# Another order of the pieces inside an expert, tables one expert further ahead, and another order at the end of the shared part

**Profile.** How to read it: one execution, slowest core, us unless ns; L and a number is a source line. 1 busy time by engine, 2 the same in 40 slices (tenths; PEclk the granted TensorE clock), 3 DMA queues, 4 the chain that set the end, 5 groups by cost and what they waited for, 6 DMA issues and landing times.

```text
span 1012.6 us, 15845 instructions
## 1 busy us (share of the span) xinstructions
PE 982.0 (97%) x5534; PEld 870.0 (86%) x5534; DVE 712.8 (70%) x1446; ACT 551.0 (54%) x1024; POOL 439.1 (43%) x414
## 2 busy tenths in 40 slices
PE   7899999999989999999999999999999999999994
PEld 4688788788878888899999999999999989889894
DVE  6766556356678877777777778778878777777651
ACT  4763353353223666666565656666665555655652
POOL 2202002002012656556665655666565665565432
PEclk9999999999999999999999999999999999999998
DMA  9301200101116588777878777887877777778743
GB/s 311 113 1 39 89 19 22 63 1 63 51 59 198 150 196 190 159 164 190 182 172 171 179 184 171 189 184 174 179 182 172 196 170 202 173 192 175 207 100 47
DMA packets 81697, 143.75 MB, mean 142 GB/s; under 512 B 7720, under 2 KB 42792, under 8 KB 81616
## 3 DMA queue, kind: packets, MB, share of 16 engines
q0 software_dynamic: 23264, 53.90, 29.7%
q1 hardware_dynamic: 57776, 87.77, 27.5%
q10 hardware_dynamic: 576, 1.05, 0.3%
HBM read 107.94 MB, written 34.75 MB: 141 GB/s over the span
## 4 chain that ended last, share of the span: by engine, by line
PE 83%; DVE 9%; ACT 4%; issue 3%; DMA 1%; POOL 0%; DVEq 0%; POOLq 0%; ACTq 0%
PE bank L1655 22%; PE bank L1656 22%; PE bank L1657 22%; PE bank L1975 4%; PE bank L1922 4%; PE bank L1675 2%; PE bank L1832 1%; PE bank L2001 1%; PE bank L2000 1%; DVE e_full L1100 1%; ACT e_full L720 1%; PE bank L1754 1%; ACT ehT L995 1%; DVE stats L1132 1%; DMA ctx_sb<-in_ctx 1%
## 5 line engine op out<-in xcount | busy, mean ns | idle before, releaser
L618 POOL DMA_INDIRECT out<-ys,add_idx x115 | 272.0, 2365 | 193.0 <-ACT ys L962 167.7
L1655 PE MATMUL bank<-eT,e_full 128*128 128x384 f32 (+11 forms) x512 | 177.9, 348 | 0.0
L1657 PE MATMUL bank<-eT,e_full 128*128 128x384 f32 (+11 forms) x512 | 175.4, 343 | 0.0
L1656 PE MATMUL bank<-eT,e_full 128*128 128x384 f32 (+11 forms) x512 | 175.4, 343 | 0.0
L600 POOL DMA_INDIRECT eg<-xn_rows,idx x96 | 105.1, 1095 | 48.4 <-POOL idx L595 21.4
L1655 PE MATMUL bank<-e_down,ehT 128*128 128x512 f32 (+1 forms) x288 | 113.5, 394 | 1.9 <-DVE ehT L1584 1.9
L1656 PE MATMUL bank<-e_down,ehT 128*128 128x512 f32 (+1 forms) x288 | 112.7, 391 | 0.0
L1657 PE MATMUL bank<-e_down,ehT 128*128 128x512 f32 (+1 forms) x288 | 112.4, 390 | 0.0
L1656 PEld LDWEIGHTS bank<-eT,e_full 128*128 128x128 f32 x512 | 96.4, 188 | 2.2
L1655 PEld LDWEIGHTS bank<-eT,e_full 128*128 128x128 f32 x512 | 96.2, 188 | 2.3
L1657 PEld LDWEIGHTS bank<-eT,e_full 128*128 128x128 f32 x512 | 96.2, 188 | 1.1
(11 more groups left out here) (245 smaller groups left out, 2256.5 us busy)
## 6 DMA issues: line engine op xcount, KB each, us to landing
raw<-in_L_ffn_w_gate SPq DMA_DIRECT2D x32, 704.0 KB, 6.0
raw<-in_L_ffn_w_up SPq DMA_DIRECT2D x32, 704.0 KB, 4.4
raw<-in_L_ffn_w_down SPq DMA_DIRECT2D x32, 512.0 KB, 4.7
raw<-in_L_ffn_w_down SPq DMA_DIRECT2D x32, 192.0 KB, 5.0
out<-x_sb SPq DMA_DIRECT2D x16, 256.0 KB, 2.0
xn_rows<-xn SPq DMA_DIRECT2D x14, 256.0 KB, 2.0
x_sb<-in_x SPq DMA_DIRECT2D x3, 1024.0 KB, 9.8
ctx_sb<-in_ctx SPq DMA_DIRECT2D x4, 512.0 KB, 3.9
```

The lines of the kernel that those rows point to most:

```text
L618: pool.indirect_dma_start(out=out_rows, in_=ys[j][0:rows, :], in_offset=None, out_offset=bass.IndirectOffsetOnAxis(ap=add_of(q, j)[0:rows, ...
L1655: pe.matmul(ps, lhs[0], rhs[0], start=start, stop=False)
L1656: pe.matmul(ps, lhs[0], rhs[1], start=False, stop=False)
L1657: return pe.matmul(ps, lhs[1], rhs[0], start=False, stop=stop)
```

**Starting point.**

| what | before |
|---|---|
| time, median of 3 runs | 1013.56 us (1011.84 to 1013.94) |
| time of the profiled execution | 1014.35 us |
| its span | 1012.6 us |
| PE busy | 982.0 us (97%) |
| DVE busy | 712.8 us (70%) |
| ACT busy | 551.0 us (54%) |
| POOL busy | 439.1 us (43%) |
| PE in the chain that ended last | 83% |
| granted PE clock, mean | 0.993 |

**Task.**

```python
def _moe_block(x2d, wg_router, w_gate, w_up, w_down, ws_gate, ws_up, ws_down):   # T=2048, D=512
    scores = jax.nn.softmax(x2d @ wg_router.T, axis=-1)                          # E=32 experts
    topk_w, topk_idx = jax.lax.top_k(scores, 6)
    topk_w = topk_w / (jnp.sum(topk_w, axis=-1, keepdims=True) + 1e-20)
    ...
    g = jnp.einsum('ecd,edf->ecf', xe, w_gate)                                   # F=352
    u = jnp.einsum('ecd,edf->ecf', xe, w_up)
    ye = jnp.einsum('ecf,efd->ecd', jax.nn.silu(g) * u, w_down)
    ...
    sh = jax.nn.silu(x2d @ ws_gate) * (x2d @ ws_up) @ ws_down                    # 704 wide
    return y + sh

x = x + jnp.tanh(g_xattn[0]) * attention(_layernorm(x), ctx_1024, Wq, bq, Wk, bk)   # 4 batches of 512 rows
x = x + jnp.tanh(g_ffn[0]) * moe(_layernorm(x), ...)
```

**Change tried.** Inside an expert the third tile comes first: rest, pair, T0, T1 on PE, and ACT and DVE follow in that order. The down product takes its chunks in the order third tile, T0, T1, so T1's chunk is the last. T0 uses banks 2 and 3 and T1 banks 0 and 1 (it was the other way about; pair and rest stay in 0 and 1). The tables are filled for expert e+4 and their values made for expert e+5, one expert further ahead. In the shared part of the last batch the routing weights are chosen first, the experts are ordered after the rows are placed, each shared product stands ahead of the table values, and the test for rows beyond the experts' tiles goes to the end. At the start, ACT issues the loads of x only once the first memset is done, and PE runs six instead of seven filling matmuls.

```diff
-        GU_BANK = [(0, 1), (2, 3)]
+        GU_BANK = [(2, 3), (0, 1)]
...
         def _(act):
+            act.wait_ge(dense_ready, 1)
             for lt in range(LT):
                 act.dma_start(x_sb[:, lt, :], ...).then_inc(x_tile_in[lt], 16)
...
                 def body(n, blocks):                     # ACT
-                    silu(0, n)
+                    copy_rest(n)
+                    silu_rest(n)
+                    silu_pair(n)
                     if left:
                         eT_hi_part(e + 1, 1 - q, 0)
                         eT_hi_part(e + 1, 1 - q, 1)
-                    h_hi(0, n)
+                    h_hi(2, n)
                     weights(GATE)
-                    silu(1, n)
+                    silu(0, n)
                     ...
+                    h_hi(0, n)
+                    weights(UP)
+                    silu(1, n)
                     h_hi(1, n)
-                    weights(UP)
-                    copy_rest(n)
-                    silu_rest(n)
-                    silu_pair(n)
-                    h_hi(2, n)
                     weights(DOWN)
...
             best_last(3)
             choose_mask(last)
+            choose_weights(last)
             shared_h(last, 0)
             shared_h_lo(last, 0)
-            order_experts()
             place()
             shared_h(last, 1)
+            order_experts()
             shared_h_lo(last, 1)
-            choose_weights(last)
+            shared_h(last, 2)
             dve.wait_ge(routed, B)
             table_values(0, 0)
-            shared_h(last, 2)
             shared_h_lo(last, 2)
+            shared_h(last, 3)
             table_values(1, 1)
-            shared_h(last, 3)
             shared_h_lo(last, 3)
             shared_h(last, 4)
             finish_tables(0)
...
             table_values(3, 1)
+            rows_beyond()
...
                 def next_values():
-                    if e + 4 < E:
-                        table_values(e + 4, q)
+                    if e == 0:
+                        table_values(4, 0)
+                    if e + 5 < E:
+                        table_values(e + 5, 1 - q)

                 def body(n):                             # DVE
-                    make_eh(0, n)
+                    add_rest(n)
+                    make_rest(n)
+                    make_pair(n)
                     if left:
                         eT_lo_part(e + 1, 1 - q, 0)
                         eT_lo_part(e + 1, 1 - q, 1)
-                    h_lo(0, n)
+                    h_lo(2, n)
                     weights(GATE)
-                    if left == 2 and q == 0 and e:
-                        finish_tables(i + 1)
-                    make_eh(1, n)
+                    make_eh(0, n)
                     ...
+                    h_lo(0, n)
+                    if q and e < E - 4:
+                        finish_tables(i + 2)
+                    make_eh(1, n)
                     h_lo(1, n)
                     if e == 0:
                         finish_tables(1)
-                    add_rest(n)
-                    make_rest(n)
-                    make_pair(n)
-                    h_lo(2, n)
                     weights(UP)
                     weights(DOWN)
                     next_values()
...
-            keep_clock(7)
+            keep_clock(6)
...
                 def body(n, blocks):                     # PE
-                    gate_up_T(0, n)
-                    if 0 < e < E - 3:
-                        fill_table(e + 3, 1 - q, i + 1 + q)
+                    gate_up_rest(n)
+                    gate_up_pair(n)
                     if left:
                         turn_e(e + 1, 0)
                         turn_e(e + 1, 1)
+                    gate_up_T(0, n)
+                    if e == 1:
+                        fill_table(4, 0, 2)
+                        fill_table(5, 1, 2)
+                    elif 1 < e < E - 4:
+                        fill_table(e + 4, q, i + 2)
+                    if left:
+                        turn_e(e + 1, 2)
+                        ...
                     gate_up_T(1, n)
                     ...
-                    gate_up_rest(n)
-                    gate_up_pair(n)
...
-                            down_T(j, range(KF - 1))
+                            down_T(j, (KF - 1, 0))
                         for j in range(blocks):
-                            down_T(j, (KF - 1,), 1 if j < blocks - 1 else BLK - j)
+                            down_T(j, (1,), 1 if j < blocks - 1 else BLK - j)
```

More of the change, by code:

```diff
@@ L971, in silu @@
                 def silu(t, n):
-                    act.wait_ge(e_gu, 4 * e + t + 1)
+                    act.wait_ge(e_gu, 4 * e + t + 3)
                     if e:
-                        act.wait_ge(e_lo, KF * (e - 1) + t + 1)
+                        act.wait_ge(e_lo, KF * (e - 1) + t + 2)
                     act.activation(S["eh"][t][:, 0:n], bank[GU_BANK[t][0]][:, 0:n], ACT.Silu).then_inc(e_silu, 1)
                 def copy_rest(n):
-                    act.wait_ge(e_gu, 4 * e + 3)
+                    act.wait_ge(e_gu, 4 * e + 1)
                     if e:
-                        act.wait_ge(e_lo, KF * e)
+                        act.wait_ge(e_lo, KF * (e - 1) + 1)
                     act.activation(S["part"][0:HALF, 0:n], bank[REST_BANK][HALF:P, 0:n], ACT.Copy
@@ L988, in silu_pair @@
                 def silu_pair(n):
-                    act.wait_ge(e_gu, 4 * e + 4)
+                    act.wait_ge(e_gu, 4 * e + 2)
                     act.activation(S["part"][HALF:P, 0:n], bank[PAIR_BANK][0:HALF, 0:n], ACT.Silu).then_inc(e_silu, 1)
                 def h_hi(t, n):
-                    act.wait_ge(e_h, 4 * e + t + (1 if t < 2 else 2))
+                    act.wait_ge(e_h, 4 * e + (t + 3 if t < 2 else 2))
                     m = P if t < KF - 1 else FR
@@ L1314, in order_experts, with rows_beyond @@
                 dve.tensor_scalar(S["order"][:], S["keys_i"][:], E - 1, None, ALU.bitwise_and).then_inc(order_ready, 1)
-                link(dve.tensor_tensor(S["over"][:], keys[:], most_key[:], ALU.subtract))
+            def rows_beyond():
+                link(dve.tensor_tensor(S["over"][:], S["keys"][:], most_key[:], ALU.subtract))
                 link(dve.tensor_reduce(S["most"][:], S["over"][:], AX, ALU.max))
                 dve.tensor_scalar(S["most_i"][:], S["most"][:], 0.0, None, ALU.max).then_inc(most_ready, 1)
-                dve.wait_ge(order_ready, 1)
             def table_values(e, par):
+                if e == 0:
+                    dve.wait_ge(order_ready, 1)
                 expert = expert_at(dve, e)
@@ L1555, in _ @@
             table_values(3, 1)
+            rows_beyond()
             def dve_expert(e, q, left, i):
                 def make_eh(t, n):
-                    dve.wait_ge(e_silu, 4 * e + t + 1)
+                    dve.wait_ge(e_silu, 4 * e + t + 3)
                     eh = S["eh"][t][:, 0:n]
@@ L1569, in make_rest @@
                 def make_rest(n):
-                    dve.wait_ge(e_silu, 4 * e + 3)
+                    dve.wait_ge(e_silu, 4 * e + 1)
                     dve.tensor_tensor(S["eh"][2][HALF:HALF + Q, 0:n], S["rest"][Q:2 * Q, 0:n],
@@ L1574, in make_pair @@
                 def make_pair(n):
-                    dve.wait_ge(e_silu, 4 * e + 4)
+                    dve.wait_ge(e_silu, 4 * e + 2)
                     dve.tensor_tensor(S["eh"][2][0:HALF, 0:n], bank[PAIR_BANK][HALF:P, 0:n],
@@ L1579, in h_lo @@
                 def h_lo(t, n):
-                    dve.wait_ge(e_hi, KF * e + t + 1)
+                    dve.wait_ge(e_hi, KF * e + (t + 2 if t < 2 else 1))
                     m = P if t < KF - 1 else FR
@@ L1954, in gate_up_T @@
                 def gate_up_T(t, n):
[L1956 to L1962, removed]
+                    if t == 1:
+                        pe.wait_ge(e_h, 4 * e + 2)
+                    elif e:
+                        pe.wait_ge(e_h, 4 * (e - 1) + 3)
+                        pe.wait_ge(y_scaled, blocks_to(e))
                     for p in range(2):
@@ L1970, in gate_up_rest @@
                 def gate_up_rest(n):
-                    pe.wait_ge(e_h, 4 * e + 1)
+                    pe.wait_ge(eT_lo, blocks_to(e + 1))
+                    pe.wait_ge(w_ready, 3 * e + 2)
+                    if e:
+                        pe.wait_ge(e_h, 4 * e)
                     for c in range(KD):
@@ L1986, in down_T @@
                 def down_T(j, ts, n=1):
-                    if KF - 1 in ts:
+                    if 1 in ts:
                         pe.wait_ge(e_lo, KF * e + KF)
@@ L1991, in down_T @@
                         k = P if t < KF - 1 else FR
-                        last = t == KF - 1
+                        first, last = t == KF - 1, t == 1
                         rhs = [e_down_w[q][i][0:k, t, :] for i in range(2)]
@@ L1996, in down_T @@
                                           [S["ehT"][0:k, t, a + j * P:a + (j + 1) * P] for a in (0, MAIN + HALF)],
```

(25 more changed lines are left out.)

**After the run.** About level: a run takes 0.43% less time than it did.

The kernel after the change takes 1008.97 us (median of six runs, 1008.18 to 1009.38), the one before 1013.75 us in the same comparison. The medians lie 4.8 us apart. The ratio of the runs is 0.9957, with a 95% interval from 0.9947 to 0.9967: faster by 0.43%. The profiled execution took 1009.38 us, its span is 1007.6 us against 1012.6.

What follows compares the result with a forecast made beforehand. PE was taken to bound the kernel, busy 982.0 of 1012.6 us, so only its waits and clock could change. Gains of 4.2 + 3 + 0.5 less 1.5 gave 6.2 us, from 1013.6 to 1007.4 us, range 1003.5 to 1012.0.

Steps and rivals of the forecast that it cites:

- The shared part: Shared part of the last batch: third shared product ready near 283 us, wanted at 287, so some 4.2 us go.
- The start: Start of the kernel: x loads stand back for the context load, for which PE waited 1.1 us; 0.5 us won.
- Late waits among the experts: Experts: PE's waits for table values (1.6 us) and the third tile's low part (1.9 us) mostly end; 3 us together.
- the end of the waits for table values: Experts: table values made one expert further ahead end PE's waits for them, 1.6 us.
- the losses: Experts: T0's low part, needed when T1 ends, stands behind more DVE work; 1.5 us of new small waits.

**Why the time came out inside the range, and which steps were wrong.**

**What the measured gain is.** The 4.8 us come from the start and the shared part, and the new treatment of the experts adds nothing in sum, because it loses in the second expert what it wins in the late ones: with only the start and the shared part changed the kernel took 1008.5 us, with the whole change 1009.0, before 1013.8.

**The shared part: right.** The prediction said that 4.2 us would go, 2.6 of waiting for the third shared product and 1.6 of half clock after it. Up to the end of the first expert the kernel is 5.4 us ahead, of which 1.1 were there from the start: 4.3 us.

**The start: too small.** The loads of x, held back for the context load, were put at 0.5 us. TensorE began to transpose the context rows at 4.90 us instead of 6.02, still after a wait of 0.4 us for them, so it was their earlier arrival that counted. The 1.1 us stayed through the attention part, whose waits on VectorE moved along with it.

**Late waits among the experts: right that they go, wrong in size, and wrong in one reason.** The prediction added up the listed idle time, 1.6 and 1.9 us, and took 3 us. Between starts of matmuls each of these waits costs more than its listed idle (0.66 us for one listed as 0.38), and from the twentieth expert to the last 6.8 us were won, 5.4 of them at the nine waits. Another 0.45 us is a table fill that the change does in the second expert instead; the remaining microsecond, in steps of 0.1 to 0.3 us without a listed wait, was not traced. The prediction gave the end of the waits for table values (the values from which VectorE and TensorE make an expert's table of row numbers) to the greater distance. With the distance alone, in the old order, all four were still there (1.6 us); with the new order and the old distance none was, and the values were ready 5.5 us before they were wanted instead of 0.06. The order ends both kinds.

**The step that failed: the losses.** It forecast 1.5 us of small waits spread over the experts, for the low part of the product of T0 (the first full tile of 128 hidden columns). There was none in the experts from the third on. Instead, 6.2 us were lost in one place, the second expert, of which about 0.45 are the extra table fill. Two things meet there. The transposes of the next expert's rows now stand ahead of T0's product, and the tables that their gathers need are finished 3.0 us before the first expert ends instead of 6.9, since the new order puts the product ahead of them last; the gathers also took 5.8 us instead of 3.6: waits of 0.6 and 2.2 us. And raising the tables' distance by one makes VectorE build two sets of values in the first expert, behind which the two halves of its fourth output block wait to be added: 0.7 us more. After these stops nine matmuls ran at half clock, 1.5 us more, and the remaining 0.7 us is time around the stops that is not listed as idle. The diff has a special case for the first expert (a second set of values), and the prediction put no price on it.

**The main cause of the small gain is shown by undoing it.** With the two halves added ahead of the table values the kernel took 0.7 us less than the changed one, with the tables of the third and fourth expert made earlier 1.3 us less, and with both 3.7 us less, 1005.3. With the tables earlier and the old distance in place of the new one the kernel took 1003.0 us, 6 us less than the changed one, without a wait of TensorE in any expert. In that kernel the experts' new order, with those earlier tables, brings 5.5 us against the kernel that has the new shared part and start but the old order and distance (1008.5), so the order was sound. The greater distance ate 4.7 us of it (1007.7 less 1003.0) and the late tables 1.3 us. The old distance without the earlier tables was not run.

**A slow loss that was not forecast.** From the second to the nineteenth expert the changed kernel falls back by 1.0 us, 0.02 to 0.1 us in each down product. It is the same in the kernel with the old distance (from 5.3 to 4.4 us of lead), so it belongs to the order, in which the chunk with 96 rows is now first in each block's turn and alternates with chunks of 128, where it used to stand at the end in one run. What in the order costs is open: the later down products, of three blocks, alternate in the same way and mostly took 6.20 or 6.21 us instead of 6.17 to 6.20 where nothing waited.

In the profiles the sum is 1.1 at the start, 4.3 in the shared part and 6.8 in the late experts, less 6.2 in the second expert and 1.0 in the slow loss: 5.0 us. The undersized loss (1.5 against 6.2) and the undersized gains (3 against 6.8, 0.5 against 1.1) cancelled in part, so the forecast of 1007.4 us lay only 1.6 us off. That it came so near is partly luck.

**What to carry to other kernels.**

When a software pipeline is made deeper by one stage, look at the stage where the depth grows: one iteration does two stages' work, and whatever stands behind it in that engine's list is late. A greater distance that moves producer and consumer together leaves their slack as it is (the four waits for table values stayed, 1.6 us); to end a wait between them, move one against the other. And where two waits end within a microsecond or two of each other (here 343.5 and 344.9 us), undo both at once before judging either: here they gave 0.7 and 1.3 us alone and 3.7 together.

**What the runs showed of the hardware.**

A short stop of TensorE had a second price. After stops of 2.19 us (with 0.63 before and 0.73 behind it) and of 2.64 us, matmuls started 0.37 and 0.43 us apart instead of 0.20 and 0.23, which is the lower of its two clock levels (1.2 instead of 2.4 GHz): nine in the first case, in the second six, between one of 0.59 and one of 0.31. The stretches around both showed a granted clock of 0.97. After a stop of 1.16 us, in the kernel with the halves first and the tables earlier, the granted clock stayed at 1.00 from 320 to 352 us. The Trainium skill, "TensorE: Matmul & The Clock Gate", section "HAM oscillation — how this bites in real kernels", states that a wait for a DMA can send the array back to the low clock, so that the next piece of work starts cold. The trace agrees in part: the wait for the gathered rows was followed by 1.5 us of loss, but the next work began at the full clock. Two matmuls after the last of the three waits started 0.20 us apart (345.13 and 345.33 us), and the slow ones began at 345.56, 2.1 us after the long stop had ended. With the stop of 2.64 us the first matmul was slow already.

The gathers of 256 KB each (128 rows of 512 float32) took 5.8 us from issue to landing in the kernel after (median of three, 333 to 344 us), while they and the loads of the weights moved up to 422 GB/s together. In the kernel before, the same three took 3.6 us. The Trainium skill, "DMA: Bandwidth & Descriptors", section "Anatomy of one DMA — SWDGE (gpsimd) path", gives 2.0 us plus one microsecond for each 436 KB; an estimate of 2.6 us by that page is a microsecond below the 3.6 and less than half of the 5.8 that the runs measured. The load of the weights beside the gathers is the likely reason for the difference between the two, and was not tested by itself.

The down products of four blocks became a little longer with the new order. PE's timeline of the kernel after in the sixth expert:

```profile
449.97 0.40 PE L1663 MATMUL bank<-e_down,ehT 96*128 96x512 f32 x1
450.21 0.40 PE L1664 MATMUL bank<-e_down,ehT 96*128 96x512 f32 x1
450.45 0.39 PE L1665 MATMUL bank<-e_down,ehT 96*128 96x512 f32 x1
450.68 0.40 PE L1663 MATMUL bank<-e_down,ehT 128*128 128x512 f32 x1
```

The starts stand 0.22 to 0.24 us apart in either order, with 0.24 more often in the new one. The 33 starts of this down product span 7.37 us instead of 7.30 in the old order. What makes this was not tested.
